# A 32-byte gap in the middle of each partition's row of a staged embedding table (DLRM tower, one core)

## The chip, the cores and the metric

The kernel runs on one core of a Trainium2 chip. The metric is the device time of one execution in microseconds (us); lower is better. The profile is one profiled execution of the same program.

## The reference, cut to what matters

For each of 512 samples, one row of 128 floats is looked up in each of 26 embedding tables, and the dense vector is set beside them. All pairs of the 27 vectors are multiplied, and the 351 products go with the dense vector through three layers.

```python
e = jnp.stack([tbl_0[ids[:, 0]], tbl_1[ids[:, 1]], ..., tbl_25[ids[:, 25]]], axis=1)
combined = jnp.concatenate([e, r_dense_x[:, None, :]], axis=1)
interact = jnp.einsum('bfd,bgd->bfg', combined, combined)
z = interact[:, TRIU_I, TRIU_J]                      # 351 pairs
h = jnp.concatenate([z, r_dense_x], axis=1)
h = jnp.maximum(h @ W_top1 + b_top1, 0.0)            # 479 -> 512
h = jnp.maximum(h @ W_top2 + b_top2, 0.0)            # 512 -> 256
y = h @ W_top3                                       # 256 -> 1
```

Nine tables have 1000 rows, nine 1250, the others 12500 or 125000; all are float32.

## The kernel before

The batch is cut into four tiles of 128 samples. There are two ways to a looked-up row.

- **Gathered.** GpSimd (L347) issues one indirect DMA for a tile and a slot: 128 rows of 512 bytes come into `rows`, and TensorE turns them into columns (L371). There are 22, 18, 15 and 15 of them for the four tiles, 70 in all, one after another. `gathered[t][q]` counts the landings of a turn of up to four slots.
- **Compared.** Eleven small tables (n = 0 to 10; n = 0 to 8 have 1000 rows, n = 9 and 10 have 1250) are loaded whole. Table n lies in `table_sb` on 125 partitions, 8 rows of 512 bytes on each (4,096 bytes), or 10 (5,120 bytes); these lie side by side in the DRAM table too, so that a partition's part is one contiguous piece on both sides. There are LOADS = 3 places. ScalarE makes a rounded copy `high` (`high_part`, L509), VectorE the rest `low` = table - high (`low_part`, L596), and VectorE makes one-hot rows by comparing ids with row numbers (L590, one instruction for each of the 8 or 10 chunks). TensorE multiplies `high` and then `low` with the one-hot rows (L381), which gives the looked-up columns.

ScalarE copies what either way makes in `fill_ps` into `columns` (L524 for gathered, L529 for compared). When all columns of tile t are there (`COMPLETE[t]`), TensorE makes the pair products of the tile (L447), VectorE and ScalarE pack them, TensorE turns them back (L465) and runs the layers (L398, L468, L411, L421). While it does so for one tile it fills columns of the next; the order is written out by hand in `BEFORE` and is the same on all engines, so each engine meets its waits in that order. ScalarE makes `high` of table n right behind a named fill (`HIGH_AFTER`), between its copies into `columns`.

SyncE issues all plain DMAs. A table takes three: the ids (L297), partitions 0 to 119 (L301) and partitions 120 to 124 (L302). Both of the last count on `table_in[n]`, and `high_part` waits for 32. The order and the waits of the later ones:

```python
            load_table(5)

            sp.wait_ge(table_in[5], 32)
            sp.dma_start(w1p[:, 2, :], w1_pairs[:, 2, :]).then_inc(w1_in, 16)
            sp.wait_ge(gathered[0][-1], 16 * len(turns_of(0)[-1]))
            load_table(6)
            sp.wait_ge(table_in[6], 32)
            load_table(7)
            sp.wait_ge(table_in[7], 32)
            sp.dma_start(w2_sb[:, :, :], w2).then_inc(w2_in, 16)
            sp.wait_ge(w2_in, 16)
            for n in range(8, len(HOT)):
                load_table(n)
                sp.wait_ge(table_in[n], 32)
```

So from table 6 on one load follows another. `w2` is one contiguous piece of 4,096 bytes for each of 128 partitions, `w1p[:, c, :]` one of 2,048 bytes for each of 128.

Of the kernel before, what the change touches and what calls it, by code (L numbers as in the profile page):

```python
# [30 lines left out]
F32 = mybir.dt.float32  # L31
# [5 lines left out]
ALU = mybir.AluOpType  # L37

P = 128
D = 128  # L40
# [37 lines left out]
LARGE = [f for f in range(TABLES) if f not in TABLES_1000 + TABLES_1250]  # L78
FEATURES = LARGE + list(TABLES_1250) + list(TABLES_1000) + [DENSE]
LOADS = 3  # L80
RP = 125
RP16 = RP // 15 * 15

# [3 lines left out]
HOT = list(range(TABLES - 1, min(HOT_FROM) - 1, -1))  # L87
# [4 lines left out]
MOST = max(CHUNKS)  # L92
# [67 lines left out]
def dlrm_tower(nc, ids, hot_ids, tables, dense_t, w1_pairs, w1_dense, b1, w2, b2, w3, eye, out):  # L160
# [17 lines left out]
    with ctx:  # L178
        def sb(name, shape, dt=F32):
            return ctx.enter_context(nc.sbuf_tensor(name, shape, dt))  # L180
# [3 lines left out]

        ids_sb = sb("ids_sb", [P, tiles, TABLES], I32)
        rows = sb("rows", [P, rows_kept, D])
        table_sb = sb("table_sb", [RP, LOADS, MOST * D])
        high = sb("high", [RP, 2, MOST * D], F32R)
        low = sb("low", [RP, 2, MOST * D], F32R)
        hot_ids_sb = sb("hot_ids_sb", [P, LOADS, IDS_ROW], I16)  # L190
# [42 lines left out]
        low_set = sem("low_set")  # L233
# [16 lines left out]
        y_set = sem("y_set")  # L250
        y_out = sem("y_out")

        def hidden1(t, m):


            return mid_ps[:, m // 2, m % 2, :]
# [30 lines left out]
        @block.sync  # L287
        def _(sp):
            sp.dma_start(ids_sb[:, :, :], ids.rearrange("(t p) f -> p t f", p=P)).then_inc(ids_in, 16)

            def load_table(n):
                if n >= LOADS:
                    sp.wait_ge(low_set, n - LOADS + 1)
                    sp.wait_ge(high_set, n - LOADS + 1)
                    sp.wait_ge(one_hot_set, CHUNK0[n - LOADS + 1])
                wide = PARTS * (PART[n] + GAP)
                sp.dma_start(hot_ids_sb[:, n % LOADS, 0:wide],  # L297
                             hot_ids[n, :, 0:wide]).then_inc(hot_ids_in[n], 16)
                table = tables[FEATURES[HOT[n]]].rearrange("(p k) d -> p (k d)", k=CHUNKS[n])
                long = CHUNKS[n] * D  # L300
                sp.dma_start(table_sb[0:RP16, n % LOADS, 0:long], table[0:RP16, :]).then_inc(table_in[n], 16)  # L301
                sp.dma_start(table_sb[RP16:RP, n % LOADS, 0:long], table[RP16:RP, :]).then_inc(table_in[n], 16)  # L302

            load_table(0)
            sp.dma_start(eye_sb[:, :], eye).then_inc(eye_in, 16)
            load_table(1)
            sp.dma_start(dense_sb[:, :], dense_t).then_inc(dense_in, 16)
            sp.dma_start(b1_sb[:, :], b1).then_inc(small_in, 16)
            sp.dma_start(b2_sb[:, :], b2).then_inc(small_in, 16)
            sp.dma_start(w3_sb[:, :], w3).then_inc(small_in, 16)  # L310
            load_table(2)
            load_table(3)
            sp.dma_start(w1p[:, 0, :], w1_pairs[:, 0, :]).then_inc(w1_in, 16)
            sp.dma_start(w1d[:, :], w1_dense).then_inc(w1_in, 16)
            load_table(4)
            sp.dma_start(w1p[:, 1, :], w1_pairs[:, 1, :]).then_inc(w1_in, 16)
# [14 lines that stand above are left out]
            sp.wait_ge(y_set, tiles)  # L331
            sp.dma_start(out.rearrange("b a -> a b"), y_sb[:, :]).then_inc(y_out, 16)
            sp.wait_ge(y_out, 16)
# [168 lines left out]
        @block.scalar  # L502
        def _(act):
            def high_part(n):
                act.wait_ge(table_in[n], 32)
                if n >= 2:
                    act.wait_ge(filled, HOT_FILL[n - 2] + 1)
                long = CHUNKS[n] * D
                nc.scalar.activation(high[:, n % 2, 0:long], table_sb[:, n % LOADS, 0:long],  # L509
                                     ACT.Copy).then_inc(high_set, 1)  # L510

            def fill(t, place):
                for kind, number, hot, turn in FILLS[t][place]:
                    if kind == "2":
                        second_hidden(t - 1)
                        continue
                    if kind == "3":
                        outputs(t - 1)
                        continue
                    act.wait_ge(filled, number + 1)  # L520
                    bank = fill_ps[:, number % 2, :, :]
                    if kind == "t":
                        tile, slots = turn[0], turns_of(turn[0])[turn[1]]
                        nc.scalar.activation(  # L524
                            columns[:, tile, :, slots.start:slots.stop],
                            bank[:, 0:len(slots), :].rearrange("d f b -> d b f"), ACT.Copy).then_inc(columns_set, 1)
                    else:
                        picked = slice(HOT_TILE[hot], HOT_END[hot])
                        nc.scalar.activation(columns[:, picked, :, HOT[hot]], bank[:, picked, :],  # L529
                                             ACT.Copy).then_inc(columns_set, 1)  # L530
                    if number in HIGH_AFTER:
                        high_part(HIGH_AFTER.index(number))

            def second_hidden(t):
                for n in range(1 if DVE_HELPS[t] else m2):
                    act.wait_ge(h2_done, m2 * t + n + 1)
                    if t and n == 0:
                        act.wait_ge(y_done, t)
                    nc.scalar.activation(h2[:, n, :], hidden2(n), ACT.Relu, bias=b2_sb[:, n:n + 1]).then_inc(h2_set, 1)

            def outputs(t):
                if not DVE_HELPS[t]:
                    act.wait_ge(y_done, t + 1)
                    nc.scalar.activation(y_sb[:, t * P:(t + 1) * P], out_ps[0:1, m2, :], ACT.Copy).then_inc(y_set, 1)

            high_part(0)
            high_part(1)
            act.wait_ge(dense_in, 16)
            for t in range(tiles):
                nc.scalar.activation(columns[:, t, :, DENSE], dense_sb[:, t * P:(t + 1) * P],  # L550
                                     ACT.Copy).then_inc(dense_set, 1)

            for t in range(tiles):
                fill(t, DOTS)
                fill(t, AMID)
                act.wait_ge(products_set, 2 * t + 1)
                if t:
                    act.wait_ge(pairs_turned, t)
                kept, made = pack_band()
                nc.scalar.activation(kept, made, ACT.Copy).then_inc(packed_act, 1)  # L560
                fill(t, TURN1)
                fill(t, TURN2)
                act.wait_ge(pairs_turned, t + 1)
                early = int(t == tiles - 1)
                if early:
                    nc.scalar.activation(pairs[:, 0, :], turned(t, 0), ACT.Copy).then_inc(pairs_set, 1)  # L566
                    act.wait_ge(pairs_turned, t + 2)
                nc.scalar.activation(pairs[:, early:, :], pairs_ps[0:NROW, early:NCHUNK, :],
                                     ACT.Copy).then_inc(pairs_set, 1)
                fill(t, LAYER1)  # L570
                if t == 0:
                    act.wait_ge(small_in, 48)
                for m in range(m1):
                    if m % 2 == 0:
                        act.wait_ge(h1_done, 2 * t + m // 2 + 1)

                    nc.scalar.activation(h1[:, m, :], hidden1(t, m), ACT.Relu,  # L577
                                         bias=b1_sb[:, m:m + 1]).then_inc(h1_set, 1)
            second_hidden(tiles - 1)

        @block.vector
        def _(dve):
# [10 lines left out]
            def low_part(n):  # L593
                long = CHUNKS[n] * D
                dve.wait_ge(high_set, n + 1)
                nc.vector.tensor_tensor(low[:, n % 2, 0:long], table_sb[:, n % LOADS, 0:long],  # L596
                                        high[:, n % 2, 0:long].bitcast(F32), ALU.subtract).then_inc(low_set, 1)

            nc.vector.memset(warm_sb[:, :], 0.0).then_inc(warm_set, 1)  # L599
            for t in range(tiles):  # L600
# [85 lines left out]
```

## Time and profile before

| | |
|---|---|
| time, median of 3 runs | 114.48 us (114.4 to 115.49) |
| time of the profiled execution | 114.0 us |
| its span, first to last instruction | 112.2 us |
| TensorE's mean granted clock | 0.985 of full |
| busy in the span | PE 94.5, DVE 72.7, POOL 70.2, ACT 42.7 us |
| DMA queue of SyncE (q1) | 9.00 MB, 33.4% of 16 engines |
| DMA queue of GpSimd (q0) | 4.59 MB, 17.1% of 16 engines |

PE is TensorE, ACT ScalarE, DVE VectorE, POOL GpSimd, SP SyncE. The span leaves out 1.8 us around the first and last instruction.

### The profile page before, as it was taken

To read this page: it belongs to the slowest core of one execution; us is meant where nothing else is said; L and a number is where in the kernel's file an instruction comes from. 1 tells how busy PE (TensorE), PEld (TensorE's weight loads), DVE (VectorE), ACT (ScalarE), POOL (GpSimd) and SP (SyncE) were. 2 spreads that over 40 slices of the span, in tenths; PEclk is the share of its full clock that TensorE was granted. 3 is DMA by queue.
4 is the path that set the end of the run, shared out by engine and by line. 5 is a ranking of instruction groups with operands and counts; after the bars stand their busy time and mean duration, and the time that the engine had idled before them with its cause. 6 is when DMAs were issued, how large, how long until landed. Compare 5 with 4: busy or idle time off the path is not lost.

```text
span 112.2 us, 3727 instructions
## 1 busy us (share of the span) xinstructions
PE 94.5 (84%) x1632; PEld 83.4 (74%) x1632; DVE 72.7 (65%) x144; ACT 42.7 (38%) x80; POOL 70.2 (63%) x76
## 2 busy tenths in 40 slices
PE   5999769692795979899987299999979999699992
PEld 5998456551674969899884299999859799497880
DVE  6999999999999916999999920698000510016001
ACT  4021915807218061664153604263322343511150
POOL 1777777777777777777778776777777773000000
PEclk9999999999999999999999958999999999999999
DMA  2989999999555758368486682122121221000000
GB/s 49 219 218 234 233 221 262 245 218 232 129 155 135 184 93 219 99 222 201 100 197 148 152 198 54 53 70 53 45 54 47 64 63 48 0 6 6 0 6 1
DMA packets 7405, 13.83 MB, mean 123 GB/s; under 512 B 2589, under 2 KB 4125, under 8 KB 7389
## 3 DMA queue, kind: packets, MB, share of 16 engines
q1 hardware_dynamic: 5149, 9.00, 33.4%
q0 software_dynamic: 2240, 4.59, 17.1%
q8 instruction: 13, 0.21, 0.8%
q14 instruction: 3, 0.02, 0.1%
HBM read 13.58 MB, written 0.00 MB: 121 GB/s over the span
## 4 chain that ended last, share of the span: by engine, by line
PE 38%; DMA 26%; POOL 19%; issue 7%; ACT 5%; SPq 3%; DVE 1%
POOL rows L347 19%; DMA table_sb<-in_tbl 18%; PE dot_ps L447 8%; PE mid_ps L468 8%; PE fill_ps L381 7%; DMA w_sb<-in_w 3%; DMA rows<-in_tbl,ids_sb 3%; PE out_ps L411 3%; PE fill_ps L371 3%; PE mid_ps L398 3%; PE pairs_ps L411 2%; SPq L301 2%; PE pairs_ps L391 2%; ACT columns L524 2%; DMA ids_sb<-in_ids 2%
## 5 line engine op out<-in xcount | busy, mean ns | idle before, releaser
L347 POOL DMA_INDIRECT rows<-in_tbl,ids_sb x70 | 69.7, 996 | 23.1 <-issue 20.5
L590 DVE TENSOR_SCALAR one_hot<-hot_ids_sb,numbers 125x513 fp32r<-125x513 int16 (+2 forms) x92 | 49.3, 608 | 0.2 <-PE fill_ps L381 0.2
L381 PE MATMUL fill_ps<-one_hot,high 125*128 125x512 f32 (+2 forms) x92 | 20.1, 365 | 0.5 <-ACT columns L529 0.5
L529 ACT ACTIVATE columns<-fill_ps 128x512 f32<-128x512 f32 (+2 forms) x11 | 9.5, 860 | 25.9 <-PE fill_ps L381 25.8
L381 PE MATMUL fill_ps<-one_hot,low 125*128 125x512 f32 (+2 forms) x92 | 18.6, 346 | 0.0
L447 PE MATMUL dot_ps<-columns 128*32 128x27 f32 x1024 | 13.2, 196 | 5.5 <-ACT columns L524 4.4
L371 PE MATMUL fill_ps<-eye_sb,rows 128*128 128x128 f32 x70 | 11.1, 280 | 7.8 <-DMA rows<-in_tbl,ids_sb 5.2
L630 DVE STREAM_TRANSPOSE products<-dot_ps 128x416 f32<-128x416 f32 x8 | 4.5, 595 | 19.9 <-PE dot_ps L447 14.2
L447 PEld LDWEIGHTS dot_ps<-columns 128*32 128x32 f32 x1024 | 11.3, 110 | 8.1 <-ACT columns L524 4.5
L381 PEld LDWEIGHTS fill_ps<-one_hot,high 125*128 125x128 f32 x92 | 15.5, 201 | 2.0 <-ACT columns L529 0.7
L381 PEld LDWEIGHTS fill_ps<-one_hot,low 125*128 125x128 f32 x92 | 15.6, 195 | 1.6 <-DVE low L596 0.2
L509 ACT ACTIVATE high<-table_sb 125x1024 fp32r<-125x1024 f32 (+1 forms) x11 | 12.0, 1095 | 11.6 <-DMA table_sb<-in_tbl 11.6
L371 PEld LDWEIGHTS fill_ps<-eye_sb,rows 128*128 128x128 f32 x70 | 7.8, 140 | 10.9 <-issue 5.5
L596 DVE TENSOR_TENSOR low<-table_sb,high 125x1024 fp32r<-125x1024 f32 (+1 forms) x11 | 13.9, 1262 | 0.0
L468 PE MATMUL mid_ps<-pairs,w1p 128*128 128x128 f32 x96 | 11.9, 277 | 0.4 <-ACT pairs L566 0.4
L468 PEld LDWEIGHTS mid_ps<-pairs,w1p 128*128 128x128 f32 x96 | 11.2, 192 | 0.8 <-ACT pairs L566 0.6
L524 ACT ACTIVATE columns<-fill_ps 128x512 f32<-128x512 f32 (+3 forms) x20 | 10.8, 549 | 2.5 <-PE fill_ps L371 2.2
L607 DVE TENSOR_SCALAR h<-pairs_ps,b_sb 128x128 f32<-128x128 f32 x2 | 0.7, 351 | 15.8 <-PE pairs_ps L411 15.8
L429 PE MATMUL out_ps<-warm_sb 128*128 128x192 bf16 x68 | 8.4, 306 | 1.2 <-DVE warm_sb L599 1.2
L429 PEld LDWEIGHTS out_ps<-warm_sb 128*128 128x128 bf16 x68 | 7.9, 124 | 1.5 <-DVE warm_sb L599 1.2
L577 ACT ACTIVATE h<-mid_ps,b_sb 128x128 f32<-128x128 f32 x16 | 5.0, 364 | 7.6 <-PE mid_ps L468 7.6
L411 PE MATMUL out_ps<-h,w_sb 128*128 128x128 f32 x32 | 5.1, 281 | 0.0
(30 smaller groups left out, 48.6 us busy)
## 6 DMA issues: line engine op xcount, KB each, us to landing
table_sb<-in_tbl SPq DMA_DIRECT2D x9, 480.0 KB
table_sb<-in_tbl SPq DMA_DIRECT2D x2, 600.0 KB
rows<-in_tbl,ids_sb POOLq DMA_INDIRECT x70, 4.5
w1p<-in_w_pairs SPq DMA_DIRECT2D x3, 256.0 KB, 8.6
hot_ids_sb<-in_hot_ids SPq DMA_DIRECT2D x4, 131.2 KB, 6.1
w_sb<-in_w SPq DMA_DIRECT2D x1, 512.0 KB, 3.5
hot_ids_sb<-in_hot_ids SPq DMA_DIRECT2D x4, 99.0 KB, 5.4
dense_sb<-in_dense_t SPq DMA_DIRECT2D x1, 256.0 KB, 7.8
```

Of the source, the lines that this page charges most:

```text
L347: nc.gpsimd.indirect_dma_start(out=rows[:, gather_at[t] + slot, :], out_offset=None, in_=tables[f], in_offset=bass.IndirectOffsetOnAxis(ap ...
L371: last = nc.tensor.transpose(bank[:, c, :], rows[:, gather_at[tile] + slot, :], eye_sb[:, :])
L381: last = nc.tensor.matmul(bank[:, first:end, :].rearrange("d t b -> d (t b)"), part[:, hot % 2, k * D:(k + 1) * D], one_hot[:, hot % 2, at ...
L411: last = nc.tensor.matmul(hidden2(n), w2_sb[:, m, n * P:(n + 1) * P], h1[:, m, :], start=m == 0, stop=m == m1 - 1)
L429: nc.tensor.matmul(out_ps.rearrange("p a b -> p (a b)")[:, 0:WARM_WIDE], warm_sb[:, 0:P], warm_sb[:, 0:WARM_WIDE], start=True, stop=True)
L447: last = nc.tensor.matmul(dot_ps[sample * SLOTS:(sample + 1) * SLOTS, half, g * seconds:(g + 1) * seconds], slots, slots[:, 0:J], start=Tr ...
L468: return nc.tensor.matmul(hidden1(t, m), w1p[:, c, m * P:(m + 1) * P], pairs[:, c, :], start=False, stop=c == NCHUNK - 1, skip_group_check ...
L509: nc.scalar.activation(high[:, n % 2, 0:long], table_sb[:, n % LOADS, 0:long], ACT.Copy).then_inc(high_set, 1)
L524: nc.scalar.activation(columns[:, tile, :, slots.start:slots.stop], bank[:, 0:len(slots), :].rearrange("d f b -> d b f"), ACT.Copy).then_i ...
L529: nc.scalar.activation(columns[:, picked, :, HOT[hot]], bank[:, picked, :], ACT.Copy).then_inc(columns_set, 1)
L590: nc.vector.tensor_scalar(one_hot[:, n % 2, k * PARTS * part:(k + 1) * PARTS * part], spread[:, :, 0:part], numbers[CHUNKS[n]][:, k:k + 1] ...
L596: nc.vector.tensor_tensor(low[:, n % 2, 0:long], table_sb[:, n % LOADS, 0:long], high[:, n % 2, 0:long].bitcast(F32), ALU.subtract).then_i ...
```

## The change

`table_sb` gets for each of its three places two halves with 8 spare floats (32 bytes) behind each. A table of 4,096 bytes on a partition is stored as two pieces of 2,048 bytes, one of 5,120 as two of 2,560, with the gap between them. The DRAM side is the same bytes in the same order. The two DMAs of a table, ScalarE's copy and VectorE's subtraction read and write the row as two pieces; their number and order, every wait and every other instruction stay. The tensor takes 192 bytes more on each partition.

```diff
+PAD = 8
-        table_sb = sb("table_sb", [RP, LOADS, MOST * D])
+        table_sb = sb("table_sb", [RP, LOADS, 2, MOST * D // 2 + PAD])
+        def in_halves(n):
+            return table_sb[:, n % LOADS, :, 0:CHUNKS[n] // 2 * D]
...
-                table = tables[FEATURES[HOT[n]]].rearrange("(p k) d -> p (k d)", k=CHUNKS[n])
-                long = CHUNKS[n] * D
-                sp.dma_start(table_sb[0:RP16, n % LOADS, 0:long], table[0:RP16, :]).then_inc(table_in[n], 16)
-                sp.dma_start(table_sb[RP16:RP, n % LOADS, 0:long], table[RP16:RP, :]).then_inc(table_in[n], 16)
+                table = tables[FEATURES[HOT[n]]].rearrange("(p s k) d -> p s (k d)", s=2, k=CHUNKS[n] // 2)
+                into = in_halves(n)
+                sp.dma_start(into[0:RP16], table[0:RP16]).then_inc(table_in[n], 16)
+                sp.dma_start(into[RP16:RP], table[RP16:RP]).then_inc(table_in[n], 16)
...
-                nc.scalar.activation(high[:, n % 2, 0:long], table_sb[:, n % LOADS, 0:long],
+                nc.scalar.activation(high[:, n % 2, 0:long].rearrange("p (s w) -> p s w", s=2), in_halves(n),
...
-                nc.vector.tensor_tensor(low[:, n % 2, 0:long], table_sb[:, n % LOADS, 0:long],
-                                        high[:, n % 2, 0:long].bitcast(F32), ALU.subtract).then_inc(low_set, 1)
+                nc.vector.tensor_tensor(low[:, n % 2, 0:long].rearrange("p (s w) -> p s w", s=2), in_halves(n),
+                                        high[:, n % 2, 0:long].bitcast(F32).rearrange("p (s w) -> p s w", s=2),
+                                        ALU.subtract).then_inc(low_set, 1)
```

## Rows read from the trace of the kernel before

**Rows 1.** The chain that ended last: start us, us, what.
```profile
30.33 3.33 DMA rows<-in_tbl,ids_sb
...
46.04 3.50 DMA w_sb<-in_w
...
50.47 4.61 DMA table_sb<-in_tbl
...
55.97 5.50 DMA table_sb<-in_tbl
...
61.49 1.27 ACT high L509
```

**Rows 2.** TensorE in order of time, x instructions, idle time before in brackets.
```profile
28.80 0.63 PE L371 MATMUL fill_ps<-eye_sb,rows 128*128 128x128 f32 x4 [2.61 <-DMA rows<-in_tbl,ids_sb]
...
34.33 0.44 PE L371 MATMUL fill_ps<-eye_sb,rows 128*128 128x128 f32 x2 [0.72 <-ACT columns L529]
...
63.72 1.83 PE L447 MATMUL dot_ps<-columns 128*32 128x27 f32 x128 [2.79 <-ACT columns L524]
65.48 2.08 PE L381 MATMUL fill_ps<-one_hot,high 125*128 125x256 f32 x8
...
70.50 1.47 PE L381 MATMUL fill_ps<-one_hot,high 125*128 125x256 f32 x10
```

**Rows 3.** ScalarE in order of time, idle time before in brackets.
```profile
40.97 1.05 ACT L509 ACTIVATE high<-table_sb 125x1024 fp32r<-125x1024 f32 x1
...
56.19 1.06 ACT L509 ACTIVATE high<-table_sb 125x1024 fp32r<-125x1024 f32 x1
...
59.58 0.86 ACT L529 ACTIVATE columns<-fill_ps 128x384 f32<-128x384 f32 x1 [1.84 <-PE fill_ps L381]
61.49 1.27 ACT L509 ACTIVATE high<-table_sb 125x1280 fp32r<-125x1280 f32 x1 [1.06 <-DMA table_sb<-in_tbl]
...
69.25 1.27 ACT L509 ACTIVATE high<-table_sb 125x1280 fp32r<-125x1280 f32 x1
```

**Rows 4.** DMA queue q1, 50.00 to 55.20 us (table 8): packets, MB, share of 16 engines.
```profile
q1 hardware_dynamic: 289, 0.58, 48.8%
```

**Rows 5.** The same, 32.20 to 32.90 us (`w1p`).
```profile
q1 hardware_dynamic: 105, 0.19, 73.1%
```

**Rows 6.** The same, 48.00 to 48.80 us (`w_sb`).
```profile
q1 hardware_dynamic: 75, 0.28, 90.0%
```

**Rows 7.** The same, 52.30 to 53.60 us (table 8).
```profile
q1 hardware_dynamic: 80, 0.29, 84.4%
```

**Rows 8.** The same, 57.60 to 59.60 us (table 9).
```profile
q1 hardware_dynamic: 101, 0.49, 95.2%
```

**Rows 9.** SyncE's DMA issues in order of time: start us, us.
```profile
0.74 0.45 SPq L289 DMA_DIRECT2D ids_sb<-in_ids  x1
1.25 0.49 SPq L297 DMA_DIRECT2D hot_ids_sb<-in_hot_ids  x1
...
33.68 0.35 SPq L297 DMA_DIRECT2D hot_ids_sb<-in_hot_ids  x1
```

**Rows 10.** VectorE's groups by shape: count, busy us, mean ns, idle before.
```profile
L590 DVE TENSOR_SCALAR one_hot<-hot_ids_sb,numbers 125x513 fp32r<-125x513 int16 x32 | 21.2, 736 | 0.0
...
L590 DVE TENSOR_SCALAR one_hot<-hot_ids_sb,numbers 125x258 fp32r<-125x258 int16 x28 | 11.1, 470 | 0.2 <-PE fill_ps L381 0.2
L596 DVE TENSOR_TENSOR low<-table_sb,high 125x1024 fp32r<-125x1024 f32 x9 | 10.9, 1214 | 0.0
...
L596 DVE TENSOR_TENSOR low<-table_sb,high 125x1280 fp32r<-125x1280 f32 x2 | 3.0, 1476 | 0.0
```

**Rows 11.** GpSimd's queue q0, 75.00 to 95.00 us.
```profile
q0 software_dynamic: 503, 1.05, 20.5%
```

**Rows 12.** The tile `rows`: its 70 gathers, issue to landing.
```profile
DMA to landing us min/median/max: 2.5/4.5/8.0
```

**Rows 13.** The page's group of GpSimd's gathers: busy us, mean ns, idle us before.
```profile
L347 POOL DMA_INDIRECT rows<-in_tbl,ids_sb x70 | 69.7, 996 | 23.1 <-issue 20.5
```

**Rows 14.** Stretch 64.67 to 68.08 by engine, then PEclk (1.00 is full), DMA share, GB/s.
```profile
64.67:68.08 3.41, 3.41 (x64) 3.27 (x53) 0.59 (x1) 0.00 (x0) 2.62 (x3) 0.50 0.64 151
```

## The prediction

> **What bounds the kernel now.** The page's busy shares come first: TensorE is busy for 84% of the span, VectorE for 65%, and nothing is full. So the chain that ended last has to say which wait counts, and it is read in order of time. Between 34 and 63 us it is made almost wholly of SyncE's queue: the last gather of tile 0 lands, and then tables 6 and 7, `w_sb`, and tables 8 and 9 are loaded one after another, each issued when the one ahead has landed, 3.50 us for `w_sb` and 4.61 to 5.50 us for each of the four tables [rows 1]. Table 9 lands at 61.47, ScalarE's `high` starts at 61.49, two copies into `columns` stand behind it, and tile 1's products start at 63.72, after TensorE was idle for 2.79 us [rows 1, 2]. From there the chain runs mostly on TensorE.
>
> The next view is ScalarE in order of time, for how hard this bound is. Before `high` of table 9 it was idle for 1.06 us, since 60.43, where the copy out of `fill_ps` had ended [rows 3]. So table 9 is late by 1.06 us against the other side (VectorE's one-hot rows, TensorE's fills), and that is all the end can gain from faster loads alone. In the other direction there is no slack: each 0.1 us that table 9 lands later, the products start 0.1 us later.
>
> The other tables of that stretch have slack: table 8 landed at 50.47 + 4.61 = 55.08 and was wanted at 56.19, and the row of `high` at 40.97 stands for that of tables 6 and 7 ahead of it, which waited for nothing of DMA either [rows 1, 3]. They matter only by what they add in front of table 9: tables 6, 7, 8 and 9 each add their own delay, d, so table 9 moves by 4d. Table 10 is issued from 61.5 on, the same shift behind, and is wanted at 69.25, 7.8 us later [rows 3]; a load like table 9's 5.50 us plus 0.9 us of issuing ends 1.4 us ahead of that.
>
> Before 30 us the loads are queued several deep, and only the first is wanted at once. I give a delay of table 0 no price: it moves VectorE's side, which has the 1.06 us of cover just read, and if that cover is gone it costs what table 0 is late.
>
> **The packets.** In the stretch with all DMAs of table 8 q1 has 289 packets [rows 4]: 125 of a whole row of the table, 128 of the ids, and 36 = 16 + 15 + 5 small ones, one for each engine that a DMA used. Hence 15 engines take 8 rows each, and five of them one more, 9 rows or 36.9 KB. After the change such an engine has 18 packets of 2 KB. What is a packet worth? I take engine time per MB: share x 16 x stretch / MB, in the middle of four transfers.
> - `w1p`, 2 KB packets: 0.731 x 16 x 0.70 / 0.19 = 43.1 us [rows 5].
> - `w_sb`, 4 KB: 0.900 x 16 x 0.80 / 0.28 = 41.1 us [rows 6].
> - table 8, 4 KB: 0.844 x 16 x 1.30 / 0.29 = 60.5 us [rows 7].
> - table 9, 5 KB: 0.952 x 16 x 2.00 / 0.49 = 62.2 us [rows 8].
>
> The first two differ only in packet size: halves cost 2.0 us/MB more. The last two say that under the tables' own load the time per byte is half as high again and hardly knows the packet size; what difference there is (1.7 us/MB) favours the smaller one. Why a table's packets are slower than `w_sb`'s no row tells, but the size isn't it, since both have 4 KB; so cutting packets doesn't bring back the 19 us/MB between them. On 0.0369 MB an engine, the bounds of d are +2.0 x 0.0369 = +0.07 us and -1.7 x 0.0369 = -0.06 us. I take +0.07, because it comes from the only rows that really have 2 KB packets. Four loads make 4 x 0.07 = +0.28, with table 9's larger rows +0.3 us.
>
> The Trainium skill (DMA: Bandwidth & Descriptors, Why small descriptors are slow) puts a fixed cost of about 3 cycles on each packet, beside one for every 32 bytes. Estimate by it: 2 x (64 + 3) against 128 + 3, 2.3% for the halves; [rows 5, 6] show 4.9%, worked out from MB of two digits, so the trace agrees in sign and order and the sum would be +0.1 instead of +0.3 us.
>
> **SyncE's issues.** L301 stands in the chain four times. Its pattern gets a third dimension. The one issue of such a kind took 0.45 us as the first of the queue; the plain one of the ids took 0.49 as the second and 0.35 later [rows 9]. So 0 to 0.10 us an issue, 0 to 0.4 us over four; I take 0, because the cold plain issue is no shorter than the cold rearranged one. L302 is issued while L301's bytes move, and its late landing is inside d.
>
> **ScalarE and VectorE.** Both read the row in two pieces. VectorE's one-hot instruction already reads its ids in three pieces with gaps: (736 - 470) / (513 - 258) = 1.04 ns a column, with 201 ns beside it. The subtraction has (1476 - 1214) / 256 = 1.02 ns a column and 166 ns beside it [rows 10]. A gap costs at most 35 ns an instruction; 11 of them lie on VectorE's side, up to 0.4 us within 1.06 us of cover. ScalarE's `high` of table 9 is on the chain once: 0 to 0.04 us, taken as 0. That other tensors move by 192 bytes is taken as 0 as well; no row prices it, and nothing excludes a little of either sign.
>
> **The sum.** 114.0 us (profiled execution) + 0.3 = 114.3. The median of the runs lies 0.48 above that execution, so 114.8 us.
>
> **Rivals.**
>
> *The gathers get in front (slower).* Beside each table load GpSimd's gathers go through the same 16 engines. A gather's share costs an engine 0.205 x 16 x 20 / 1.05 = 62 us/MB, so 0.26 us for its 4 KB [rows 11]. If the engines take turns between the queues by packets, a table of 18 packets meets twice as many turns as one of 9, and one more gather packet may go through before its last. That is 0.26 a load, with 0.07 from above 0.33, over four loads +1.3 us: 115.8 us. With slower issues as well, 116.2. It passes 1% at d = 0.29. For it: gathers wait 4.5 us in the median and 2.5 at best, so some are queued up [rows 12]. Against: one comes only every 1.3 us (0.996 of work and 20.5 / 70 = 0.29 of issuing) [rows 13], and what is in the queue when a load of 5 us ends has mostly been served by then anyway.
>
> The Trainium skill (DMA: Bandwidth & Descriptors, Queues, rings and completion order) says that each DMA engine goes round-robin between queues packet by packet. By that rule this rival has its mechanism, and the next has too.
>
> *Gathers and loads both quicker (faster).* With shorter packets a gather waits less behind a table, and a stalled start of a load may be shorter. TensorE was idle 2.61 us for gathers at 28.80; but of that the products of tile 0 could gain only some 0.6 us, because the last gathers land at 33.66 and their turn starts at 34.33 now [rows 1, 2]. That moves the other side from 60.43 to about 59.8. If d is -0.27 or below, table 9 comes at 60.4 and the whole 1.06 us is won: 113.4. There is more behind it: the clock. TensorE's granted clock was 0.50 (1.2 GHz of 2.4) from 64.67 to 68.08, soon after the idle 2.79 us [rows 2, 14]. Eight matmuls of 256 columns took 2.08 there, ten took 1.47 at full clock, so 1.18 for eight [rows 2]: 0.9 us lost on 2.08 of the 3.41 us, by the same ratio up to 1.4 on all of it, if nothing else were waited for. If a shorter idle time keeps the clock up, that comes back: 113.4 - 1.4 = 112.0. Against all of it: the time per byte of [rows 7, 8] gives no reason for d below -0.06, which makes 4d = -0.24.
>
> *The transfer isn't cut.* The DRAM side stays contiguous; if a row still moves as one packet, only the instructions differ, and the time is 114.5.
>
> **How the numbers follow.** A measurement of this kernel tells some 1% (1.1 us) from no change. Forecast 0.45 (114.2 to 115.5); not cut 0.05 (114.5); gathers in front 0.24 (115.2 to 116.2, beyond 1% for 0.22 of it); the faster case 0.26 (112.0 to 113.9, beyond 1% for 0.23). So faster 0.23, same 0.55, slower 0.22. The range leaves out the last tenth on each side, the kept clock below and gathers with slow issues above: 112.9 to 116.0.
>
> **What would show it.** In the profile after, q1 should have 1,375 more packets (11 x 125), 414 instead of 289 around one load. Table loads of the chain should be 4.7 to 5.6 us, 0.0 to 0.1 us longer each; ScalarE's idle time before `high` of table 9 should be about 1.4 us, and L301's issues as long as now. `high` and `low` keep 1.06 and 1.21 us. The prediction is wrong if a load of 480 KB takes under 4.3 or over 5.5 us, if the idle time is zero, or if the low-clock stretch is gone or there is another.

## The result, and the profile after

The changed kernel takes 115.96 us in the median (115.38 to 117.78) against 114.46 in runs beside it: a ratio of 1.0144, 95% interval 1.0078 to 1.021. It is slower by 1.4%. Ratios and intervals, here and below, leave disturbed executions out, so they need not equal the ratio of the medians. The profiled execution took 115.79 us (span 114.0), 1.79 more than the profiled one of before.

The chain after, in order of time (start us, us), answers to [rows 1]. SPq is SyncE's queue; L302 is the ids' issue, L306 the large issue of a table.

```profile
30.38 3.17 DMA rows<-in_tbl,ids_sb
...
33.93 0.88 SPq L306
...
34.86 5.10 DMA table_sb<-in_tbl
...
40.36 0.88 SPq L306
...
41.29 4.40 DMA table_sb<-in_tbl
...
45.70 3.53 DMA w_sb<-in_w
...
49.62 1.09 SPq L306
...
50.76 4.93 DMA table_sb<-in_tbl
...
56.10 0.88 SPq L306
...
57.02 5.78 DMA table_sb<-in_tbl
...
62.83 1.27 ACT high L514
```

Here are the same kind of pieces in the chain of before, which were not among the rows of before (L301 is the large issue there):

```profile
34.07 0.43 SPq L301
...
34.55 5.17 DMA table_sb<-in_tbl
...
40.12 0.82 SPq L301
...
40.99 5.04 DMA table_sb<-in_tbl
...
49.96 0.47 SPq L301
...
55.50 0.43 SPq L301
```

Read the two lists together. The four transfers take 20.21 us together instead of 20.32 (5.17, 5.04, 4.61 and 5.50 before), so in this pair of profiles nothing was lost in flight. The four issues take 3.73 us instead of 2.15; one of each four is longer than its fellows (1.09 for table 8 after, 0.82 for table 7 before). With the last gather of tile 0 landing 0.1 sooner and the rest within some hundredths, table 9 lands at 62.80 instead of 61.47, 1.33 us later.

ScalarE and TensorE show what waits for that; the idle time stands in brackets. They answer to [rows 2, 3].

```profile
60.00 0.86 ACT L534 ACTIVATE columns<-fill_ps 128x384 f32<-128x384 f32 x1 [1.82 <-PE fill_ps L386]
62.83 1.27 ACT L514 ACTIVATE high<-table_sb 125x1280 fp32r<-125x1280 f32 x1 [1.97 <-DMA table_sb<-in_tbl]
```

```profile
65.06 2.04 PE L452 MATMUL dot_ps<-columns 128*32 128x27 f32 x128 [3.71 <-ACT columns L529]
...
98.23 1.29 PE L452 MATMUL dot_ps<-columns 128*32 128x27 f32 x128 [0.47 <-ACT columns L529]
...
102.44 0.81 PE L452 MATMUL dot_ps<-columns 128*32 128x27 f32 x73 [0.35 <-issue]
```

ScalarE waits 1.97 us for table 9 instead of 1.06, and tile 1's products start 1.34 us later. Tile 3's start at 98.23 instead of 97.03, 1.20 later. The last 0.6 us of the difference comes behind that, 0.54 of it in the second part of tile 3's products: TensorE pauses there for 0.35 us, up to 102.44, with no releaser that the profile shows, and the rest of that part takes 0.2 us longer. I have no cause for it. A pause of 0.19 to 0.49 us ahead of the same 73 matmuls stands in seven of the twelve profiles of the experiments too, 0.22 us in one of a kernel whose ratio is 1.0002 (`both_halves_again`), so it doesn't come with the long issues.

The packets are as announced. The first line is q1 in all, the second in the 5.9 us around table 8 (50.00 to 55.90), which answers to [rows 4]:

```profile
q1 hardware_dynamic: 6524, 9.00, 31.9%
```

```profile
q1 hardware_dynamic: 414, 0.58, 38.6%
```

6,524 is 1,375 more than the 5,149 of the profile before, and 414 is 125 more than 289. The share of engine time fell from 33.4% to 31.9%. In the middle of table 9 (58.40 to 60.40), which answers to [rows 8]:

```profile
q1 hardware_dynamic: 195, 0.50, 92.5%
```

0.925 x 16 x 2.00 / 0.50 = 59.2 us/MB against 62.2: in this pair of profiles halves are no dearer under load.

Gathers land sooner, which answers to [rows 12]:

```profile
DMA to landing us min/median/max: 2.5/3.5/7.3
```

The low clock stretch [rows 14] is still there, after an idle time that is now longer:

```profile
64.70:68.11 3.41, 3.05 (x133) 3.00 (x134) 1.00 (x1) 0.31 (x2) 2.50 (x4) 0.50 0.89 224
```

### The profile page after: what moved, and what is told of

The parts are those of the page before. It is cut to its first block, busy times and chain, and to the rows that moved or that the text cites. A ratio compares the mean times of both kernels' runs of the same rounds, so it can differ in the third digit from the quotient of the medians.

```text
span 114.0 us, 3727 instructions
## 1 busy us (share of the span) xinstructions
PE 95.2 (83%) x1632; PEld 83.3 (73%) x1632; DVE 72.6 (64%) x144; ACT 42.7 (37%) x80; POOL 71.3 (63%) x76
## 3 DMA queue, kind: packets, MB, share of 16 engines
q1 hardware_dynamic: 6524, 9.00, 31.9%
## 4 chain that ended last, share of the span: by engine, by line
PE 37%; DMA 26%; POOL 18%; issue 8%; ACT 4%; SPq 4%; DVE 1%
POOL rows L352 18%; DMA table_sb<-in_tbl 18%; PE dot_ps L452 9%; PE mid_ps L473 8%; PE fill_ps L386 7%; SPq L306 3%; DMA w_sb<-in_w 3%; DMA rows<-in_tbl,ids_sb 3%; PE out_ps L416 3%; PE fill_ps L376 3%; PE mid_ps L403 3%; PE pairs_ps L416 2%; DMA ids_sb<-in_ids 2%; ACT columns L529 2%; PE pairs_ps L396 2%
## 5 line engine op out<-in xcount | busy, mean ns | idle before, releaser
L352 POOL DMA_INDIRECT rows<-in_tbl,ids_sb x70 | 70.8, 1012 | 23.1 <-issue 20.7
L452 PE MATMUL dot_ps<-columns 128*32 128x27 f32 x1024 | 14.1, 200 | 7.5 <-ACT columns L529 5.3
L452 PEld LDWEIGHTS dot_ps<-columns 128*32 128x32 f32 x1024 | 11.8, 115 | 10.2 <-ACT columns L529 5.4
L386 PEld LDWEIGHTS fill_ps<-one_hot,low 125*128 125x128 f32 x92 | 15.1, 189 | 2.3 <-DVE low L601 1.1
```

What stands on the lines that cost most here:

```text
L352: nc.gpsimd.indirect_dma_start(out=rows[:, gather_at[t] + slot, :], out_offset=None, in_=tables[f], in_offset=bass.IndirectOffsetOnAxis(ap ...
L386: last = nc.tensor.matmul(bank[:, first:end, :].rearrange("d t b -> d (t b)"), part[:, hot % 2, k * D:(k + 1) * D], one_hot[:, hot % 2, at ...
L452: last = nc.tensor.matmul(dot_ps[sample * SLOTS:(sample + 1) * SLOTS, half, g * seconds:(g + 1) * seconds], slots, slots[:, 0:J], start=Tr ...
```

## The experiments

The suspicion was at hand: SyncE's issue. Theory I says that 0.45 us more at each of four issues in the chain is the whole loss. Theory P says that it is the packets in flight, theory E that it is what happens early. First the change was put on some tables only.

**Two pieces for tables 6 to 9 alone** (`gap_chain`). Elsewhere table and load are contiguous as before, in the same wider tensor.

```diff
         def in_halves(n):
-            return table_sb[:, n % LOADS, :, 0:CHUNKS[n] // 2 * D]
+            half = CHUNKS[n] // 2 * D
+            if 6 <= n <= 9:
+                return table_sb[:, n % LOADS, :, 0:half]
+            whole = table_sb[:, n % LOADS, :, :].rearrange("p s w -> p (s w)")
+            return whole[:, 0:2 * half].rearrange("p (s w) -> p s w", s=2)
...
+                if not (6 <= n <= 9):
+                    table = tables[FEATURES[HOT[n]]].rearrange("(p k) d -> p (k d)", k=CHUNKS[n])
+                    into = into.rearrange("p s w -> p (s w)")
```

> Only tables 6 to 9, whose loads follow one another on SyncE, are stored and loaded in two pieces; tables 0 to 5 and 10 are contiguous as before. Theory I (SyncE's issue of a table in two pieces takes 0.88 us instead of 0.43, and four of them stand in front of table 9): table 9 lands 1.3 to 1.8 us later than before, time as with the change, ratio 1.010 to 1.016. Theory E (the early loads with their longer issues and shifted gathers carry the loss): ratio within 0.4% of before. Theory P (2 KB packets are slower once in flight): issue to landing longer than before by 0.3 us or more for each of the four.

Measured: ratio 1.0198 (1.0144 to 1.0251). All of the loss is there; the ratio is above the band that I gave, and its interval overlaps with that of the change. Table 9 lands at 63.2:

```profile
60.36 0.85 ACT L541 ACTIVATE columns<-fill_ps 128x384 f32<-128x384 f32 x1 [1.84 <-PE fill_ps L393]
63.23 1.27 ACT L521 ACTIVATE high<-table_sb 125x1280 fp32r<-125x1280 f32 x1 [2.02 <-DMA table_sb<-in_tbl]
```

**Two pieces for the other seven** (`gap_rest`). The condition above turned round.

> The other way round: tables 0 to 5 and 10 in two pieces, 6 to 9 contiguous. Theory I: table 9 lands where it did before (61.5 us, give or take 0.4), ratio 0.995 to 1.004. Theory E: ratio 1.010 or more, with table 9 late though its own issues are short.

Measured: ratio 1.0021 (0.9988 to 1.0054), although SyncE's issues of tables 0 to 5 and 10 are all long. Theory E falls. Table 9 lands at 60.6, 0.5 us ahead of the band that I gave, and ScalarE waits 0.28 us for it:

```profile
60.61 1.27 ACT L521 ACTIVATE high<-table_sb 125x1280 fp32r<-125x1280 f32 x1 [0.28 <-DMA table_sb<-in_tbl]
```

**2 KB packets without a gap** (`dram_halves`). A partition holds two contiguous runs of rows that lie half a table apart, so the DRAM side is in two pieces and the partition's side in one.

```diff
-                nc.gpsimd.iota(numbers[c][:, :], [[1, c]], base=0, channel_multiplier=c,
+                nc.gpsimd.iota(numbers[c][:, :], [[RP * c // 2, 2], [1, c // 2]], base=0, channel_multiplier=c // 2,
...
-                table = tables[FEATURES[HOT[n]]].rearrange("(p k) d -> p (k d)", k=CHUNKS[n])
+                table = tables[FEATURES[HOT[n]]].rearrange("(s p k) d -> p s (k d)", s=2, k=CHUNKS[n] // 2)
                 long = CHUNKS[n] * D
+                into = table_sb[:, n % LOADS, 0:long].rearrange("p (s w) -> p s w", s=2)
...
```

> No gap in table_sb; each partition holds two contiguous pieces of the DRAM table that lie half a table apart (the one-hot comparison's row numbers are changed to fit), so the DRAM side is in two pieces of 2 or 2.5 KB and the partition's side is contiguous. Theory I as a matter of any pattern in two pieces: issues of 0.88 us, ratio 1.010 to 1.016. Theory I as a matter of the two sides being cut differently: here the row of the ids load (0.45 us, DRAM side in four pieces) says that the issue stays near 0.45 us, and the ratio is 0.99 to 1.003, with 2 KB packets all the same. Theory P: 1.01 or more with short issues.

Measured: ratio 1.0024 (0.9984 to 1.0064). It has the same 6,524 packets, and its issues are short (L302 is the large one here):

```profile
54.08 0.35 SPq L297 DMA_DIRECT2D hot_ids_sb<-in_hot_ids  x1
54.48 0.43 SPq L302 DMA_DIRECT2D table_sb<-in_tbl  x1
54.95 0.34 SPq L303 DMA_DIRECT2D table_sb<-in_tbl  x1
```

So packets of 2 KB cost nothing that can be told from no change (the interval holds 0.3 us as well as nothing), and they bring nothing either. Theory P, which wanted 1.01 or more, falls.

**The gap, with the DRAM side in pieces too** (`both_halves`, and `both_halves_again`). The changed kernel with the DRAM pattern and the row numbers of the last experiment.

> The gap of the change and the DRAM side in two pieces too (half a table apart), so that both sides have pieces of one size. If the long issue comes from sides that are cut differently (DRAM contiguous, partition in pieces), it falls to 0.45 us and the ratio to 0.99 to 1.003. If it comes from the gap on the partition's side, it stays 0.88 us and the ratio 1.010 to 1.016.

The large issues took 0.43 to 0.47 us in the profile, but for one of 1.10 (table 8), and its four times lie too far apart (113.48 to 116.73 us) for an interval. It was run again:

> The gap of 32 bytes and the DRAM side in two pieces, more rounds. Its first profile has issues of 0.44 us for a table with the gap, but its few undisturbed times gave no interval. If the long issue is the whole loss, the ratio is 0.993 to 1.004 although gap, 2 KB packets and reading in two pieces are all there; if the gap or the pieces cost ScalarE, VectorE or the engines anything at the end, 1.007 or more.

Measured: ratio 1.0002 (0.9946 to 1.0058), with the gap, the smaller packets, the instructions that read two pieces and the shifted tensors all in place. Its SyncE at table 9, in order of time:

```profile
54.33 0.35 SPq L302 DMA_DIRECT2D hot_ids_sb<-in_hot_ids  x1
54.72 0.43 SPq L306 DMA_DIRECT2D table_sb<-in_tbl  x1
55.19 0.34 SPq L307 DMA_DIRECT2D table_sb<-in_tbl  x1
```

In the changed kernel the same two table issues are 0.88 and 0.76 us:

```profile
56.10 0.88 SPq L306 DMA_DIRECT2D table_sb<-in_tbl  x1
57.02 0.76 SPq L307 DMA_DIRECT2D table_sb<-in_tbl  x1
```

With both sides in pieces the large issues of tables 6 and 7 took 0.44 us too, but that of table 8 took 0.89. That one is no matter of the pattern: with table 8 in one piece it took 1.05 us in the profile of the second experiment. The gap alone makes no long issue. It takes a gap on the partition's side and a DRAM side that is contiguous.

**How the price grows.** One execution with tables in 1, 2, 4 and 8 pieces, DRAM side contiguous:

```diff
-        table_sb = sb("table_sb", [RP, LOADS, 2, MOST * D // 2 + PAD])
+        table_sb = sb("table_sb", [RP, LOADS, MOST * D + 8 * PAD])
+        PIECES = (1, 2, 4, 8, 1, 2, 2, 4, 8, 2, 2)
...
```

> One look at SyncE's issue times: tables 0 and 4 in one piece, 1, 5, 6, 9, 10 in two, 2 and 7 in four, 3 and 8 in eight, always with a gap of 32 bytes and the DRAM side contiguous. If each further piece costs issue time: about 0.43, 0.88, 1.8, 3.5 us for the large load. If it is one fixed price for a partition's side that has pieces while the DRAM side has none: 0.88 us for two, four and eight alike.

SyncE's issues for tables 2 (four pieces), 3 (eight) and 4 (one), the large load and the one of five partitions:

```profile
7.72 0.90 SPq L310 DMA_DIRECT2D table_sb<-in_tbl  x1
8.67 0.76 SPq L311 DMA_DIRECT2D table_sb<-in_tbl  x1
...
11.86 0.89 SPq L310 DMA_DIRECT2D table_sb<-in_tbl  x1
12.79 0.76 SPq L311 DMA_DIRECT2D table_sb<-in_tbl  x1
18.21 0.44 SPq L310 DMA_DIRECT2D table_sb<-in_tbl  x1
18.69 0.29 SPq L311 DMA_DIRECT2D table_sb<-in_tbl  x1
```

A fixed 0.45 us, whatever the number of pieces (2 to 8) and of partitions (5 or 120). The kernel took 117.83 us in its one execution.

**The delay by itself** (`delay_chain`). The kernel before, with one plain issue more in front of each of tables 6 to 9.

```diff
+                if 6 <= n <= 9:
+                    if n > 6:
+                        sp.wait_ge(spare_in, 16 * (n - 6))
+                    sp.dma_start(spare_sb[:, :], b1).then_inc(spare_in, 16)
                 sp.dma_start(table_sb[0:RP16, n % LOADS, 0:long], table[0:RP16, :]).then_inc(table_in[n], 16)
```

> The kernel before, with contiguous tables, and one more plain DMA issue of 0.43 us (2 KB of biases into a spare tile that nothing reads) ahead of the large load of each of tables 6 to 9. Theory I (0.45 us more on SyncE four times is the whole loss): table 9 lands 1.3 to 1.8 us later than before, ratio 1.010 to 1.018, without any table in two pieces. Theory P (packets in flight, or engines reading a row in two pieces): ratio under 1.005.

Measured: ratio 1.0149 (1.0074 to 1.0224), the size of the change, with every table contiguous. The dose was less even than planned: two of the four spare issues took 0.43 and 0.45 us, the others 1.22 and 1.75. That is 3.85 us together, twice the 1.8 that was meant. Table 9 landed only 1.9 us later than before, at 63.33, because tile 0's last gather landed 0.6 us sooner and the four transfers took 19.0 us instead of 20.3. So this shows that a later chain costs such a time without any table in two pieces; it doesn't weigh four times 0.45 us. ScalarE waited for table 9:

```profile
63.35 1.27 ACT L516 ACTIVATE high<-table_sb 125x1280 fp32r<-125x1280 f32 x1 [1.75 <-DMA table_sb<-in_tbl]
```

**Giving time back to the chain.** The ids' issue stands in front of a table's issues, and I took the ids to be wanted later than the table. First they were moved behind for all tables, in the kernel before (`ids_last`) and in the changed one (`ids_last_gap`):

```diff
-                sp.dma_start(hot_ids_sb[:, n % LOADS, 0:wide],
-                             hot_ids[n, :, 0:wide]).then_inc(hot_ids_in[n], 16)
...
                 sp.dma_start(table_sb[RP16:RP, n % LOADS, 0:long], table[RP16:RP, :]).then_inc(table_in[n], 16)
+                sp.dma_start(hot_ids_sb[:, n % LOADS, 0:wide],
+                             hot_ids[n, :, 0:wide]).then_inc(hot_ids_in[n], 16)
```

> The kernel before, with the ids load of each table issued behind its two table loads instead of ahead of them; nothing else is changed. Theory I: the chain is shorter by 0.35 us of issue and some 0.1 to 0.2 us of the ids' packets at each of four tables, so table 9 lands 1.4 to 2.2 us sooner, but the products of tile 1 can gain no more than 1.06 us, because ScalarE's copy ahead of high of table 9 ends at 60.43: ratio 0.985 to 0.995. If SyncE's chain doesn't bind, ratio 1.00.

> The changed kernel (tables in two pieces with the gap) with the ids loads behind the table loads. Theory I: the 0.35 us of the ids' issue taken out of the chain at each of four tables pays back most of the 4 x 0.45 us: ratio 1.000 to 1.005 against before. Theory P: the loss stays, 1.010 or more.

Both missed: ratios 1.0187 (1.0102 to 1.0272) and 1.017 (1.0079 to 1.0261). In the kernel before the chain did get shorter, table 9 landed at 57.9, and the products of tile 1 started at 62.51, 1.2 us sooner. But the move made a new wait at the start, where VectorE has nothing but the ids of table 0 to wait for:

```profile
6.53 5.33 DVE L590 TENSOR_SCALAR one_hot<-hot_ids_sb,numbers 125x513 fp32r<-125x513 int16 x8 [2.70 <-DMA hot_ids_sb<-in_hot_ids]
```

And at the other end TensorE now waits for gathers before tile 3's products:

```profile
95.84 0.41 PE L371 MATMUL fill_ps<-eye_sb,rows 128*128 128x128 f32 x2 [1.90 <-DMA rows<-in_tbl,ids_sb]
96.97 0.30 PE L371 MATMUL fill_ps<-eye_sb,rows 128*128 128x128 f32 x1 [0.72 <-DMA rows<-in_tbl,ids_sb]
97.75 0.44 PE L447 MATMUL dot_ps<-columns 128*32 128x27 f32 x30 [0.47 <-ACT columns L524]
```

So the move was tried again for tables 6 to 9 alone: `ids_behind = 6 <= n <= 9` chooses the place.

> The changed kernel, with the ids load behind the table loads for tables 6 to 9 alone (tables 0 to 5 and 10 keep their order, so VectorE's start isn't touched). Moving all of the ids loads took 0.8 us out of each table of the chain. Theory I: 4 x 0.8 = 3.2 us less pays back the 4 x 0.45 us of longer issues; table 9 lands at about 59.6, ahead of the other side at 60.4 to 60.9, and the ratio falls from 1.014 to 0.997 to 1.004, though all issues of 0.88 us and all 2 KB packets are still there. If the pieces cost something else as well, 1.007 or more stays.

> The kernel before with the same move for tables 6 to 9. Table 9 lands at about 58.2 instead of 61.5 and tile 1's products start 1.0 to 1.1 us sooner. Claim of the prediction (1.06 us is what the end gains): ratio 0.990. Rival found since (GpSimd's 70 gathers end at 94 us whatever the loads do, and the last turn of them, used 0.6 us later, holds back tile 3's products): 0.995 to 1.000, with TensorE idle before the last gathered turns of tile 3 until a gather lands.

> 2 KB packets with short issues (DRAM side in two pieces, no gap) and the same move of the ids loads. If GpSimd's gathers are the floor at the end, this is 0.995 to 1.002 like the one without pieces, for packets of 2 KB change nothing at the end.

Measured, in this order: on the changed kernel 1.0048 (1.0002 to 1.0094); on the kernel before 0.9969 (0.992 to 1.0018); on the one with DRAM pieces 0.9979 (0.9944 to 1.0015).

The first is just above its band. By the middle values two thirds of the loss are paid back (the intervals overlap), with all long issues there: table 9 landed at 61.30, not at 59.6, because the move takes about 0.37 us a table out and not the 0.8 that I had read from the other kernel. ScalarE has almost no wait left (0.10 us), and VectorE has a new one:

```profile
60.38 0.84 ACT L539 ACTIVATE columns<-fill_ps 128x384 f32<-128x384 f32 x1 [1.84 <-PE fill_ps L391]
61.32 1.27 ACT L519 ACTIVATE high<-table_sb 125x1280 fp32r<-125x1280 f32 x1
```

```profile
61.51 3.98 DVE L600 TENSOR_SCALAR one_hot<-hot_ids_sb,numbers 125x258 fp32r<-125x258 int16 x10 [0.73 <-DMA hot_ids_sb<-in_hot_ids]
```

And again the last gathers are what TensorE waits for:

```profile
95.96 0.41 PE L381 MATMUL fill_ps<-eye_sb,rows 128*128 128x128 f32 x2 [0.21 <-DMA rows<-in_tbl,ids_sb]
97.18 0.30 PE L381 MATMUL fill_ps<-eye_sb,rows 128*128 128x128 f32 x1 [0.81 <-DMA rows<-in_tbl,ids_sb]
97.95 0.74 PE L457 MATMUL dot_ps<-columns 128*32 128x27 f32 x63 [0.47 <-ACT columns L534]
```

The second and third show no gain that a measurement can tell, though the interval of the second leaves out the 0.990 that follows from the prediction's claim. No reading here rests on their profiles; the wait of TensorE for the last gathers, which I had announced for the second, isn't in its own. No version of this study beats the kernel before beyond its interval.

## Why the prediction was wrong

The time lies in the range, but 114.8 us was forecast as no change, and the kernel is slower by 1.4%.

**The bound: right.** SyncE's load after load, ending in table 9 and ScalarE's `high`, is what sets the products of tile 1. A change on tables 6 to 9 alone brings the whole loss (1.0198), one on the other seven brings none (1.0021), and a bare delay in the chain, uneven as it was, brings a loss of that size (1.0149). As forecast, the products start as much later (1.34 us) as table 9 lands later (1.33).

**The step that failed: "SyncE's issues", taken as 0, with 0.4 us as the upper bound.** It is the term of the sum that was mis-sized. An issue took 0.88 us instead of 0.43, four times 0.45 = 1.8 us; 1.58 between the two profiles, since one issue of before (0.82) and one of after (1.09) were longer by themselves. The 0.10 us came from the load of `ids_sb`, the first issue of all, a row that I took as "of such a kind" [rows 9]. Its DRAM side is in pieces and its partition's side contiguous. The change does the reverse. The experiment with DRAM pieces has the form of the ids' row and its price, 0.43 us; the change's form has another. The nearest row was the mirror image, and my bound was drawn from it alone.

**The packets, +0.3 us: not settled.** In the profiles before and after table 9 took 59.2 us/MB in halves against 62.2, and the four transfers together took 0.11 us less. But other profiles say the reverse. A stretch of 2 us within table 9's transfer has 58.4 us/MB with whole rows (`gap_rest`, 56.70 to 58.70) and 64.3 with halves (`both_halves_again`, 56.80 to 58.80); the four transfers took 19.3 us with whole rows in `gap_rest`, and with halves 20.6 in `gap_chain` and 19.5 in `both_halves_again`. No pair of profiles can tell 0.3 us. 2 KB packets with short issues gave 1.0024 (0.9984 to 1.0064), and 0.3 us would be 1.0026. The 3 cycles a packet of the Trainium skill (DMA: Bandwidth & Descriptors, Why small descriptors are slow) can't be seen in this; no run here shows them.

**ScalarE, VectorE and the shifted tensors as nothing: right.** `high` and `low` kept their times, and the kernel with all of that but the long issue is at 1.0002.

**The slower rival: right sign, wrong mechanism.** I gave "the gathers get in front" 115.8 us, which is where the median came out (115.96), and that is an accident. Gathers did land sooner, 3.5 us in the median instead of 4.5, and the tables' transfers didn't pay for it. Nor is it shown that the smaller packets did it: the median was 3.4 us in `delay_chain` with every row whole, and 4.5 in `gap_chain` with halves in the chain. So the turns between queues packet by packet (the Trainium skill, DMA: Bandwidth & Descriptors, Queues, rings and completion order) are neither seen nor excluded by these runs.

**The faster rival, and "that is all the end can gain": wrong.** I read 1.06 us of slack on ScalarE and let it run through to the end. Of the kernels whose chain was quicker none is faster beyond its interval; the best ratio is 0.9969 (0.992 to 1.0018), where 1.06 us would be 0.991. What holds the gain back is argued, not shown. In the profiles of `ids_last`, of the changed kernel with four ids loads behind and of the one with DRAM pieces TensorE waits for the last gathered rows of tile 3, but the profile of the kernel with 0.9969 has no such wait. In [rows 13] the 70 gathers are 1.3 us apart, 90 us in all; I used that only to argue about queues, and never asked where the 70th lands. Its issue starts at 93.01 in the profile before, at 94.42 in that of `ids_last` and at 92.86 in that of `delay_chain`, so this end moves by more than the slack in question, and no run here says why. As for the clock, TensorE's idle time before tile 1's products was 1.51 us both in the kernel with DRAM pieces and in the first one with its ids behind. The one fell to half clock right behind it, the other ran its whole span at full clock. So a shorter idle time doesn't decide it; what does isn't settled.

**What stays open.** Why `ids_last`'s ratio is as high as 1.0187: its profiled execution has the late start and the waits for gathers, but how much each is worth was not measured, and at 114.98 us it was the fastest of its six (median 116.58), so it may not show the loss. Why the last part of the changed kernel lost another 0.6 us. Why a delay on SyncE falls on a plain issue now and then; it does so most at table 8, whose large issue took 1.05 us in `gap_rest` and 1.10 and 0.89 in the two profiles with both sides in pieces, and where the spare issue took 1.75.

## What to carry to other kernels

Price the issuing engine's own time for every DMA whose pattern changes, and multiply by how often it stands in a chain of loads that wait for one another; here 0.45 us four times was the loss within the noise, and no cost of the bytes in flight could be told. For such a price look at which side of the transfer is cut: a row with the cut on the other side is no bound. And before a slack read at one wait is called a gain at the end, ask what else could be late next; here a candidate, not a proven one, is the steady stream of 70 gathers, one every 1.3 us, up to its last item.

## What the runs showed of the hardware that I had not expected

A DMA issued by SyncE from a contiguous DRAM table into a partition's row with gaps took 0.88 us to issue behind the ids' issue, and 0.43 to 0.45 when both sides were contiguous, when only the DRAM side was in pieces, or when both were; single issues were longer, up to 1.10 us. The extra was the same for 2, 4 and 8 pieces, and for 5 partitions (0.30 to 0.76). Issued first after a wait, with the ids behind it, the contiguous one took 0.32 to 0.35 us in `ids_last`, and the one with gaps still 0.88 in the changed kernel with its ids behind. The identity matrix's issue took 0.44 us behind one with gaps, and 0.36 before; but it took 0.43 in `ids_last`, behind a plain one.

TensorE's granted clock drops to half (1.2 GHz) in stretches that lie elsewhere from one profile to the next; over 29 executions of the kernel before its mean was 0.955 to 1.000. In the kernel with DRAM pieces there were two late ones, and the second lay on tile 3's products, whose first 128 took 1.93 us there against 1.29 in the changed kernel (PEclk is the figure ahead of the last two):

```profile
62.87:66.28 3.41, 3.41 (x108) 3.33 (x98) 1.64 (x2) 0.00 (x0) 2.80 (x3) 0.50 0.89 205
97.00:100.42 3.42, 2.95 (x133) 2.73 (x133) 0.00 (x0) 0.38 (x1) 0.00 (x0) 0.50 0.02 5
```

Executions of one program differ by over 1 us here (the kernel before: 113.42 to 116.71 us in one group of 17), so the verdicts above rest on ratios over several, and the profiles only on where the time stands.
